# End of stage one reordered: q of the last eight tiles first, then k beside attention, then v beside proj

### What is the reference?

```python
xn = layernorm(x)
# attention branch s
q, k, v = split(rms(xn, scale1) @ qkv_w.T)            # 16 heads of 64
q, k = exp(-0.5 * q * q), exp(-0.5 * k * k)
kv = einsum('bhnd,bhne->bhde', k, v)                  # over all rows of one sequence
z = 1 / (einsum('bhnd,bhd->bhn', q, k.sum(2)) + 1e-6)
out = einsum('bhnd,bhde,bhn->bhne', q, kv, z)
a = xn + gamma * (out @ proj_w.T + proj_b)
s = a + gamma * (gelu(rms(a, scale2) @ conv1_w.T + conv1_b) @ conv2_w.T + conv2_b)
# gated branch g, inputs and weights quantized to fp4 in blocks of 16
h = silu(fp4(xn) @ fp4(w_gate).T) * (fp4(xn) @ fp4(w_up).T)
g = silu(fp4(h) @ fp4(w_down).T)
result = x + s * g
```

### What does the change do?

The one weight buffer becomes three (v, k, q, in zones of 16,384 bytes for each partition). The loop of stage one now ends with tile 27. Tiles 28 to 31 are normalized and transposed ahead, in the table AHEAD. Then come 13 groups of q (five of tiles 24 to 27, eight of tiles 28 to 31), next the 8 k groups of tiles 28 to 31 with attention of tiles 0 to 3, next the 8 v groups with proj of tiles 0 to 3. The second sum is taken out of the accumulators after that. The residual tiles of step one are loaded into q's zone once the last q group is done. The held-back groups use two banks (3 and 4) where three were used. c2b is loaded into a buffer outside the weights. Further buffers and the waits that guard them move accordingly, two weight blocks of stage three are loaded at other places of the last step, and the casts of the stage two weights go at 1.75 for each tile (1.6 before). The core of the diff:

```diff
+PT = (1500, 500, 1500)
...
-        qkvT = at("qkvT_s", [P, 8, 3 * D], BF16, QZ)
+        vT = at("vT_s", [P, 8, D], BF16, QZ)
+        kT = at("kT_s", [P, 8, D], BF16, QZ + 16384)
+        qT = at("qT_s", [P, 8, D], BF16, QZ + 32768)
...
+        kx = [at("kx%d" % i, [P, D], BF16, WK + 28672 + 2048 * i) for i in range(2)]
...
-            return kphip[t] if t < 4 else kphi[t % 2]
+            return kphip[t] if t < 4 else kx[t - 30] if t >= 30 else kphi[t % 2]
...
-        so = [at("so%d" % i, [P, D], BF16, WK + 45056 + 2048 * i) for i in range(2)]
-        atz = [at("atz%d" % i, [P, D], BF16, WK + 53248 + 2048 * i) for i in range(2)]
-        xn2 = [at("xn2_%d" % i, [P, D], BF16, o) for i, o in enumerate(
-            [WK + 57344, WK + 59392, QZ + 45056, QZ + 47104])]
-        junk = at("junk", [P, D], BF16, WK + 61440 + 64)
+        so = [at("so%d" % i, [P, D], BF16, WK + 28672 + 2048 * i) for i in range(2)]
+        atz = [at("atz%d" % i, [P, D], BF16, WK + 24576 + 2048 * i) for i in range(2)]
+        xn2 = [at("xn2_%d" % i, [P, D], BF16, QZ + 24576 + 2048 * i) for i in range(4)]
+        junk = at("junk", [P, D], BF16, WK + 63552)
         atzT = at("atzT", [P, 4, 8, P], BF16, WK + 65600)
+        c2b_t = at("c2b_t", [P, D], F32, WK + 65600)
         hdd = at("hdd", [P, 16, 512], BF16, QZ)
         xn2T = at("xn2T", [P, 4, 8, P], BF16, QZ + 16384)
-        xx = xa + [at("xx%d" % (i + 2), [P, D], F32, o) for i, o in enumerate(
-            [WK + 49152] + [QZ + 24576 + 4096 * j for j in range(5)])]
+        xx = [at("xx%d" % i, [P, D], F32, QZ + 32768 + 4096 * i if i < 4 else
+                 WK + 45056 + 4096 * (i - 4)) for i in range(8)]
...
+        bfree = {}
 
         def kv_group(t, gi):
             b = t % 2
             n = ngroup[0]
             ngroup[0] += 1
-            bk = bank(3 + n % 3)
+            bi = 3 + n % 3 if n < 112 else 3 + (n + 1) % 2
+            bk = bank(bi)
+            wT = (kT, vT)[gi // 2]
+            c0 = 512 * (gi % 2)
...
-                    bk, xn1T[:, t % 8, ic, :], qkvT[:, ic, D + 512 * gi:D + 512 * (gi + 1)],
+                    bk, xn1T[:, t % 8, ic, :], wT[:, ic, c0:c0 + 512],
                     start=(ic == 0), stop=(ic == 7)),
-                    waits=["xn1T%d" % t, "qc%d" % (8 * (1 + gi // 2) - 8 + ic), opt("kvr%d" % (n - 3))],
+                    waits=["xn1T%d" % t, "qc%d" % (8 * (1 + gi // 2) - 8 + ic), bfree.get(bi)],
...
+            bfree[bi] = "kvr%d" % n
...
+        AHEAD = {(t, 2): [(turn, t + 2), (load_x, t + 4)] for t in range(2, 24)}
+        AHEAD.update({(t, 3): [(stats, t + 3)] for t in range(2, 24)})
+        AHEAD.update({(24, 2): [(turn, 26), (load_x, 28)], (24, 3): [(stats, 27)],
+                      (25, 0): [(turn, 27), (load_x, 29)], (25, 1): [(stats, 28)],
+                      (25, 3): [(turn, 28), (load_x, 30)], (26, 0): [(stats, 29)],
+                      (26, 2): [(turn, 29), (load_x, 31)], (26, 3): [(stats, 30)],
+                      (27, 1): [(turn, 30)], (27, 2): [(stats, 31)], (27, 3): [(turn, 31)]})
...
-        for t in range(NT):
+        for t in range(NT - 4):
...
-                if t < 2:
-                    continue
-                if gi == 2 and t + 2 < NT:
-                    turn(t + 2)
-                    if t + 4 < NT:
-                        load_x(t + 4)
-                if gi == 3 and t + 3 < NT:
-                    stats(t + 3)
+                for step, u in AHEAD.get((t, gi), []):
+                    step(u)
...
-            while t > 4 and nw < len(wjobs) and nw < (t - 4) * 1.6:
+            while t > 4 and nw < len(wjobs) and nw < (t - 4) * 1.75:
...
-            if t % 4 == 3 and t < NT - 1:
+            if t % 4 == 3:
...
         def load_xc(t):
-            w = [opt("s%d" % (t - 8))]
-            if t < 8:
-                w += ["xn1_31", "xn1_30", "xn1T31", "q7_7" if t >= 2 else None]
+            w = "q7_7" if t < 4 else "kvm31" if t < 8 else "s%d" % (t - 8)
             S.add("sy", lambda y: y.dma_start(out=xx[t % 8][:], in_=g["x"][P * t:P * (t + 1), :]),
-                  waits=w, inc="XC%d" % (t % 8), ev="xc%d" % t)
+                  waits=[w], inc="XC%d" % (t % 8), ev="xc%d" % t)
...
-        AB0 = [3, 4, 5]
-        yfree = [None, None]
+        AB0 = [5, 6, 7]
+        yfree = ["kvbd1_5", "atz3"]
...
-            n, (b0, b1) = take_y()
+            n, (b0, b1) = take_y() if t >= 4 else (1, YB[1])
             for hh, bk in enumerate((b0, b1)):
                 for ic in range(8):
                     w = ["atT%d" % t, "wc7", yfree[n]]
-                    if t < 2:
-                        w += ["kvbd1_5", "qr63", "qr62"]
...
+                          "atz3", "kvbd1_5", bfree[3], bfree[4]]
...
+        kv_mm(27)
+        for n, (s, qc) in enumerate([(6, c) for c in range(3, 8)] + [(7, c) for c in range(8)]):
+            q_group(s, qc)
+            if n == 4:
+                load_phq(0)
+            if n == 5:
+                S.add("sy", lambda y: y.dma_start(
+                    out=gb[:], in_=g["projb"].rearrange("d -> () d").broadcast_to([P, D])),
+                    waits=["xn1T31", "xn1T30"], inc="GB", ev="gb_l")
+                S.add("sy", lambda y: y.dma_start(
+                    out=c2b_t[:], in_=g["c2b"].rearrange("d -> () d").broadcast_to([P, D])),
+                    waits=["wc38"], inc="GC", ev="c2b_l")
+                S.add("gp", lambda p: p.tensor_tensor(gb[:], gb[:], gm[:], op.mult),
+                      waits=["gb_l", "wc39"], ev="gb")
+                S.add("gp", lambda p: p.tensor_tensor(gc2[:], c2b_t[:], gm[:], op.mult),
+                      waits=["c2b_l", "gb"], ev="gc2")
+            pump(PT[0])
+        for t in range(4):
+            load_xc(t)
+        steps = {1: 0, 2: 1, 4: 2, 5: 3}
+        for n in range(8):
+            kv_group(28 + n // 2, n % 2)
+            if n in steps:
+                attn(steps[n])
+                attn_z(steps[n])
+            if n >= 4:
+                prep_xc(n - 4)
+            pump(PT[1])
+        load_phq(1)
+        for n in range(8):
+            if n < 4:
+                proj(n)
+                pump(PT[2])
+            kv_group(28 + n // 2, 2 + n % 2)
+            if n % 2 == 0 and n > 0:
+                kv_mm(27 + n // 2)
+            if n < 4:
+                turn_xn2(n)
+            pump(PT[2])
         kv_mm(31)
         evac(1)
-        load_phq(0)
-        S.add("sy", lambda y: y.dma_start(out=gb[:], in_=g["projb"].rearrange("d -> () d")
-                                          .broadcast_to([P, D])),
-              waits=["xn1T31", "xn1T30"], inc="GB", ev="gb_l")
-        for j in range(4):
-            attn(j)
-            attn_z(j)
-            q_group(7, 2 * j)
-            q_group(7, 2 * j + 1)
-            pump(1000)
-        S.add("gp", lambda p: p.tensor_tensor(gb[:], gb[:], gm[:], op.mult),
-              waits=["gb_l", "wc39"], ev="gb")
-        for t in range(8):
+        for t in range(4, 8):
             load_xc(t)
-        c2b_t = at("c2b_t", [P, D], F32, QZ)
-        S.add("sy", lambda y: y.dma_start(out=c2b_t[:], in_=g["c2b"].rearrange("d -> () d")
-                                          .broadcast_to([P, D])),
-              waits=["q7_7"], inc="GC", ev="c2b_l")
-        S.add("gp", lambda p: p.tensor_tensor(gc2[:], c2b_t[:], gm[:], op.mult),
-              waits=["c2b_l", "gb"], ev="gc2")
-        for t in range(4):
-            prep_xc(t)
-        for j in range(4):
-            proj(j)
-            turn_xn2(j)
-            pump(2000)
-        load_phq(1)
...
-                if not nxt and oc == 4:
-                    up_block(0, ["s26", "atT30", "atT31"])
-                if not nxt and oc == 7:
+                if not nxt and oc == 3:
+                    up_block(0, ["s26", "s27"])
+                if not nxt and oc == 6:
+                    gate_block(1, ["xn2T28", "xn2T29", "xn2T30", "xn2T31"])
+                if not nxt and oc == 9:
                     gate_block(5, ["xcg31"])
-                if not nxt and oc == 10:
-                    up_block(5, ["xn2T28", "xn2T29"])
+                if not nxt and oc == 11:
+                    up_block(5, ["atT30", "atT31"])
             for j in range(4 if nxt else 0):
                 turn_xn2(4 * (s + 1) + j)
             if s + 1 == NS:
-                gate_block(1, ["c1_7_15"])
```

More of the change, by code:

```diff
@@ L177, in build @@
         xn2T = at("xn2T", [P, 4, 8, P], BF16, QZ + 16384)
-        xx = xa + [at("xx%d" % (i + 2), [P, D], F32, o) for i, o in enumerate(
-            [WK + 49152] + [QZ + 24576 + 4096 * j for j in range(5)])]
+        xx = [at("xx%d" % i, [P, D], F32, QZ + 32768 + 4096 * i if i < 4 else
+                 WK + 45056 + 4096 * (i - 4)) for i in range(8)]
         wg = [at("wg%d" % i, [P, 8, GB[i][1]], BF16, o) for i, o in enumerate(
-            [WK + 24576, W2, W1, W1 + 8192, W2 + 16384, WK + 32768])]
+            [QZ + 32768, QZ + 24576, W1, W1 + 8192, W2, WK + 32768])]
@@ L183, in build @@
```

(44 more changed lines are left out.)

### What did one profiled run look like?

One profiled execution on the slowest core, in us unless ns is written; L12 is line 12 of the kernel. 1 busy time (PEld: TensorE's weight loads), 2 busy tenths in 40 slices (PEclk: granted clock), 3 DMA queues, 4 the chain that ended last, 5 costly groups with the idle time before them and its releaser, 6 DMA issues.

```text
span 2072.3 us, 27533 instructions; the slowest of 8 cores (2053.0 to 2072.3 us)
## 1 busy us (share of the span) xinstructions
PE 1887.3 (91%) x8965; PEld 884.1 (43%) x9126; DVE 1662.9 (80%) x2015; ACT 791.6 (38%) x993; POOL 397.2 (19%) x356
## 2 busy tenths in 40 slices
PE   4887898873899898899899999999999999999997
PEld 2443443431344443344344444444444444444443
DVE  3688889874578987888971699999899999888886
ACT  4556776643434334445442222222232222222221
POOL 2263236614324224234230000000000000000000
PEclk9999999976789999999999999999999999999999
DMA  9678887745454564644669833333333333333232
GB/s 284 182 214 224 240 225 224 220 144 132 124 153 130 160 155 101 189 136 115 171 147 199 173 103 84 101 90 90 99 98 91 88 102 89 84 89 73 72 84 69
DMA packets 369374, 287.59 MB, mean 139 GB/s; under 512 B 301136, under 2 KB 310352, under 8 KB 368208
## 3 DMA queue, kind: packets, MB, share of 16 engines
q1 hardware_dynamic: 369232, 285.82, 51.9%
HBM read 153.63 MB, written 59.24 MB: 103 GB/s over the span
## 4 chain that ended last, share of the span: by engine, by line
PE 64%; DVE 11%; issue 9%; DMA 9%; ACT 3%; POOL 2%; SPq 2%; DVEq 0%; ACTq 0%; POOLq 0%
PE PS L980 29%; PE PS L1025 14%; PE PS L815 5%; PE PS L798 5%; PE PS L755 4%; PE PS L607 3%; DMA stg<-qkvT 2%; PE PS L581 2%; DVE q_am L216 2%; DMA xf<-w_up 2%; DVE ob L250 2%; DVE gam L247 1%; DVE atz L730 1%; DMA xf<-w_gate 1%; DVE xf L225 1%
## 5 line engine op out<-in xcount | busy, mean ns | idle before, releaser
L234 ACT ACTIVATE gam<-xf 128x1024 bf16<-128x1024 f32 (+1 forms) x196 | 197.8, 1009 | 451.2 <-DVE xf L225 445.5
L980 PE MATMUL PS<-wg,xqT 128*128 128x512 bf16 (+1 forms) x1504 | 318.2, 361 | 3.4 <-DVE so L825 1.7
L980 PE MATMUL PS<-wu,xqT 128*128 128x512 bf16 (+1 forms) x1510 | 317.5, 361 | 1.4
L244 DVE SCALAR_TENSOR_TENSOR xf<-gam,xf 128x1024 f32<-128x1024 bf16 (+1 forms) x196 | 242.6, 1238 | 52.9 <-ACT gam L234 52.5
L216 DVE TENSOR_REDUCE q_am<-xf 128x64 f32<-128x1024 f32 (+1 forms) x196 | 227.7, 1162 | 68.1 <-DMA xf<-w_gate 26.0
L581 PE MATMUL PS<-qkvT_s,xn1T 128*128 128x512 bf16 x993 | 241.1, 397 | 30.9 <-ACT sq L587 21.5
L798 PE MATMUL PS<-xn2T,c1T_s 128*128 128x512 bf16 x1024 | 246.1, 398 | 17.6 <-DMA xn2T<-xn 17.6
L247 DVE SCALAR_TENSOR_TENSOR gam<-gam,xf 128x1024 bf16<-128x1024 bf16 (+1 forms) x196 | 246.9, 1260 | 3.8 <-DVE q_sc L220 0.7
L225 DVE SCALAR_TENSOR_TENSOR xf<-xf,q_rc 128x1024 f32<-128x1024 f32 (+1 forms) x196 | 244.0, 1245 | 2.7 <-issue 0.2
L250 DVE SCALAR_TENSOR_TENSOR ob<-gam,q_sc 128x1024 bf16<-128x1024 bf16 (+1 forms) x196 | 234.7, 1198 | 4.1 <-DVE gam L247 4.0
L815 PE MATMUL PS<-c2T_s,hdd 128*128 128x512 bf16 x1000 | 224.7, 383 | 4.8 <-DVE so L825 3.4
(11 more groups left out here) (86 smaller groups left out, 1709.1 us busy)
## 6 DMA issues: line engine op xcount, KB each, us to landing
xa<-x SPq DMA_DIRECT2D x38, 512.0 KB, 5.8
xf<-x SPq DMA_DIRECT2D x32, 512.0 KB, 4.2
xr<-x SPq DMA_DIRECT2D x32, 512.0 KB, 4.7
out<-xr SPq DMA_DIRECT2D x31, 512.0 KB, 3.8
stg<-qkvT SPq DMA_DIRECT2D x24, 512.0 KB, 11.3
xx<-x SPq DMA_DIRECT2D x24, 512.0 KB, 4.7
xf<-w_gate SPq DMA_DIRECT2D x22, 512.0 KB, 5.6
xf<-w_up SPq DMA_DIRECT2D x22, 512.0 KB, 5.8
```

Of the source, the lines that this page charges most:

```text
L234: S.add("sc", lambda s: s.activation(gam[k % 2][:, 0:W], xf[k % 3][:, 0:W], AF.Abs, scale=BIG), waits=["q_y%d" % k, opt("q_out%d" % (k - 2 ...
L244: S.add("v", lambda v: v.scalar_tensor_tensor(y, gm_, FLOOR, y, op.max, op.add), waits=["q_g%d" % k, "q_y%d" % k], ev="q_t%d" % k)
L980: S.add("pe", lambda pe, wts=wts, bi=bi, j=j, b0=b0, ic=ic: pe.matmul(bank(b0 + j, GB[bi][1]), xqT[t % 3][:, ic, :], wts[bi][:, ic, :], st ...
```

### How long did it take before?

| | before |
|---|---|
| time, median of 3 runs | 2076.81 us (lowest 2070.04) |
| profiled execution, its own time | 2073.88 us |
| its span, slowest core | 2072.3 us |
| spans of the 8 cores | 2053.0 to 2072.3 us |
| TensorE (PE) matmul busy | 1887.3 us (91%) |
| VectorE (DVE) busy | 1662.9 us (80%) |
| ScalarE (ACT) busy | 791.6 us (38%) |
| GpSimd (POOL) busy | 397.2 us (19%) |

### Did it help?

The kernel now needs 1.4% less time.

The changed kernel took 2047.77 us (median) against 2078.27 us for the kernel before in the same comparison: ratio 0.9858, 95% interval 0.9812 to 0.9905, so 1.4% faster. In some executions of every kernel here the cores of one half of the chip show a lower clock and the time is longer; the medians count these executions, the ratios leave them out (without them it is 2045.65 us against 2076.81). The forecast was 2031 us with a range of 2004 to 2060. The profiled execution took 2045.65 us; its slowest core has a span of 2044.1 us.

The account below looks back on a forecast made before the run. TensorE was taken to set the time, standing still for 45.4 us; less 12 for tail and interleaving, about 33 us, plus some 12 from the clock, gives 45 us gained: 2031 us, range 2004 to 2060.

Parts of the forecast that it names:

- a gain of 45 us: Whole kernel: the forecast's sum of about 33 us from covered TensorE waits and some 12 us from the clock.
- 33 were expected: End of stage one: 45.4 us of TensorE waits less 12 us for tail and interleaving, about 33 us gained.
- The 17.4 us hang on the serial chain of the bias: TensorE's residual-side wait: c2b loads only after the last q group leaves the shared weight zone; that piece is 12.96 us.
- The new tail and imperfect interleaving cost 12 us: Before conv1: last v copy, last accumulation and six accumulator copies, plus imperfect interleaving, estimated to cost 12 us.
- 45.4 us of waits: TensorE, 380 to 530 us: waits of 17.6 (xn2), 17.4 (residual), 6.3 (v copies) and 4.1 us (q features).
- A higher clock adds 12 us: After the stops: some 12 us gained if half of the slow 175 us keeps a high clock.
- the low clock behind the stops, 0.74 and 0.83: Clock fractions of full speed at 447 to 469 us (0.74) and 580 to 600 us (0.83).
- half of the slow 175 us: Assumed share of the slow 175 us that keeps a high clock, giving some 12 us.
- the first term: Gain from covering TensorE's waits between 380 and 530 us: 45.4 less 12, about 33 us.
- The rest of the program is shifted as it is: All code outside the changed place: only moved in time, with no gain or loss counted.
- The strongest way to the other side: VectorE and transposes beside dense matmuls stall held-back groups and conv1, clock still low: only some 10 us won, about 2067 us.

### Why was the prediction right in direction and too high in size?

The forecast was 2031 us (2004 to 2060); measured were 2047.8 us against 2078.3 us before. The direction was right and the time lies in the range, but a gain of 45 us was summed up and 30 us came, and a gain of over 2% was called likelier (0.55) than one within 2% (0.41), and it was 1.4%. On the median core the parts add up to 23.6 us: 24.3 where 33 were expected, nothing where 12 were expected from the clock, and 9.3 lost and 8.6 won where nothing was expected. That the measured gain is nearer to the forecast is in part luck: it goes by the slowest core, and in the profiled execution the slowest core of the kernel before, at 0.81 of the full clock around this place, took 148.1 us for a stretch that took the median core 143.0.

**Main cause.** The gain comes from the end of stage one, where TensorE stood still twice with no other work in program order. From tile 27 to the first conv1 the median core took 143.0 us before and takes 118.7 us now; its idle time fell from 52.2 to 28.1 us and its busy time is 90.5 us in both. The two stops, 17.4 us for the residual side and 17.6 us for xn2 on the slowest core, are gone, and conv1 waits 2.4 us. Matmuls of k, v and q now fill that time, and the residual tiles are ready earlier. Two parts do this, and they overlap: the early second bias alone, in the old order, took the stretch to 129.7 us (the kernel 0.7% faster), and the new order with the bias still late took it to 124.0 us. With v put ahead of proj instead of around it, the stretch was 124.7 us.

**"The 17.4 us hang on the serial chain of the bias": right.** The second bias could be loaded only when the last q group had left the weight buffer. In the kernel before, GpSimd's first bias add started 13.5 us after the tile it needed (477.69 to 491.20 us), behind the bias product in its queue. With that load and its product moved ahead, and the order left as it was, the stop fell from 17.4 to 5.2 us and the stretch by 13.3 us. What the forecast did not see is that this part needs no reordering at all.

**"The new tail and imperfect interleaving cost 12 us": mis-sized.** The forecast laid other matmuls under both stops and allowed 12 us for a new tail and for what interleaving leaves open; 28.1 us of idle time remain on the median core. It counted 45.4 us of waits out of 52.2 us idle and left 12, which would have been a gain of 33; 24 came. The tail is small: TensorE waits 0.8 us ahead of the last accumulation and 2.4 us ahead of conv1 on every core. The rest is new: stops of up to 6.6 us for banks and copies that stand in ScalarE's queue behind a step that is waiting for tile statistics or, as in the stop of 4.5 us ahead of tile 29's accumulation, for the scale of xn2, and waits for attention's output. With the normalization of tile 31 put behind two q groups the stretch fell by another 7.8 us to 110.9 us, and the kernel to 0.9822 of the time before. The Trainium skill, page "Perfetto Trace Analysis", section "Tensor Engine Instruction (MATMUL, LD_WEIGHTS)", says that ScalarE, VectorE and GpSimd take their instructions strictly first in, first out. The trace agrees: ScalarE stood still for 7.2 us ahead of one normalization while finished banks waited behind it, and moving that instruction cut TensorE's stop there from 6.6 to 2.8 us.

**"A higher clock adds 12 us": wrong, it added nothing that shows.** The forecast took the low clock behind the stops, 0.74 and 0.83, for a price of the stops. The granted clock of the stretch rose on core 2 from 0.77 to 0.91, yet the busy time of the median core is 90.5 us in both kernels. The low clock, 0.5 of full speed (1.2 GHz) from 480 to 500 us before, lay over time in which TensorE had nothing to do: it was busy for 4.92 of those 20 us. In the changed kernel short stops bring pieces at 1.2 GHz back, now under matmuls: on core 2 TensorE was busy for 5.24 of 6.60 us and for 5.68 of 6.70 us of two of them.

Both clocks of the forecast were read from the slowest core alone, core 2, which like core 3 stood at about 0.81 there for a reason that no run here shows and that is not the stops, as other cores had the same stops (17.7 to 20.2 us on cores 0, 4 and 7 for the residual side): from 447 to 469 us core 6 of the same execution did 96 matmuls at 1.00 in 18.25 us where core 2 took 21.02 us for 96, and from 580 to 600 us cores 0 and 4 show 1.00. The window of 447 to 469 us also lies ahead of the two long stops, which end at 495 and 523 us. How the 12 us follow from "half of the slow 175 us" the forecast does not say; those 175 us contain the idle time that the first term had already counted.

Even where the clock is low over dense work, the time need not follow. From 100 to 260 us the changed kernel shows on its core 1 and then on its core 3:

```profile
100.00:260.00 160.00, 149.89 (x639) 65.35 (x638) 127.06 (x154) 108.04 (x154) 65.51 (x80) 0.81 0.80 218
```

```profile
100.00:260.00 160.00, 135.58 (x634) 60.72 (x633) 130.52 (x156) 108.53 (x155) 65.54 (x78) 0.93 0.81 221
```

Core 1 is at 0.81 and 14.3 us longer busy, with 639 and 634 matmuls, so as much work in the same time: it was idle 10 us where core 3 was idle 24. Tile 24 comes 316.5 us after the first k group on core 1 and 309.7 on core 3, but 313.6 on core 0, which is at 0.81 too, and 313.8 on core 2, at 0.91. In this stretch the slow clock used up idle time; that core 1, the latest of the eight at tile 24, lost nothing at all to it is not shown. The Trainium skill, page "TensorE: Matmul & The Clock Gate", section "Seeing it yourself", describes such a level, 13/16 of the full clock, as a current limit that takes a whole die. The traces show the level (0.81) and not the whole die: cores 2 and 3 were at 0.91 and 0.93 while cores 0 and 1 were at 0.81, and from 124 to 154 us of their spans core 3 was at 1.00 and core 1 at 0.81.

**"The rest of the program is shifted as it is": wrong twice, and the two nearly cancel, which is luck.** First, the loop ends with tile 27 now and the weight casts must be done by then, so they were made denser, 1.75 for each tile. Up to tile 24 that costs 6.9 us (306.2 to 313.1). Of the eight kernels traced (these two and six variants), the four with the old rate for most of that way take 305.4 to 307.1 us and the four with the denser one 311.0 to 315.3; the changed kernel with the old rate until tile 21 took 306.0 us. But it lost 3.9 us again from tile 24 to 27, where the casts were then densest, and reached tile 27 only 2.6 us earlier than the changed kernel (345.2 and 347.8 us after the first k group, 338.7 before). So the rate until tile 24 is worth little by itself; how the other 6.5 us divide between casts that must end by tile 27 and the tiles that are now normalized ahead was not tried, nor which engine passes the cost on. Second, stage two got 8.6 us shorter (619.8 to 611.2) because the new portions of the quantization stream leave VectorE six operations further back when attention of tile 4 comes (288 for 294). In the kernel before, with its last four portions cut so that it also stands at 288 and nothing else changed, stage two took 610.7 us and the kernel 0.9952 of its time. It was not the new buffers, which that kernel lacks, nor the earlier weight blocks of stage three: the last step, in which they are loaded, takes 57.3 us in both kernels and also with the blocks back at their old places.

**The strongest way to the other side,** that the held-back groups stall beside VectorE and the transposes and only 10 us are won, did happen in part: the stalls came, 28 us of them, but mostly behind ScalarE.

What stays open: of the 19 us that the order brings with a late bias, 6.0 us are shown for v around proj (with the bias early); how the rest divides between q first and k beside attention was not tried. The held-back groups have two banks instead of three, which was not tried alone; of the 4.6 us that k and v groups wait for banks on the slowest core, 4.0 fall in tile 27, before these groups begin.

### What carries over to other kernels?

Before reordering a joint between two stages, look in the queue of the engine that ends the wait for an instruction that waits for something late and is itself not needed yet; here one bias load and its product were worth 13 of 24 us. When other matmuls are laid over a stop, count what the interleaved work needs from ScalarE and VectorE in program order too, and put each step that waits for statistics behind the copies that free banks; here one such move gave 7.8 us. Read a granted clock on all cores before calling it the price of a stop. And when portions of a background stream are changed, expect later stages to move by some us either way: compare them by milestones on all cores before giving the credit to the change.

### What did the runs show of the hardware that was not expected?

- TensorE at 0.81 of full speed for 160 us (core 1) did as many matmuls as at 0.93 (core 3), 639 and 634; the added 14.3 us of busy time came out of idle time.
- Six operations' difference in where a stream stands on VectorE's queue changed 620 us of work by 9.1 us, with the same instructions.
